# Quantised feed-forward: gate rows of all groups first, then up rows with the sigmoid stage beside them

## The diff under test

All gate products are made first, for all 8 groups; then all up products. The turned inputs of all groups stay on chip (`xqT`), so that the second pass over them needs no further turning. The gate's maxima are taken group by group from SBUF, and its global scale is made between the two passes. The sigmoid stage, its three ScalarE passes and its VectorE passes, moves into the up pass of the same block, and VectorE also takes the maxima of the up rows from SBUF there. The block ffs with its barrier goes. The ring of PSUM banks for products grows from 4 to 6. To make room, the quantised rows use one buffer instead of two, and with one of the two sigmoid buffers they lie in the memory of the untransposed weights (`w_all`), which has been read by then.

```diff
-        self.w_in = m.sb("w_in", [P, 2, IC, D])
-        self.w_d = m.sb("w_d", [P, KC, I])
+        self.w_all = m.sb("w_all", [P, 3 * IC * D])
+        self.w_in = self.w_all[:, 0:2 * IC * D].rearrange("p (n c d) -> p n c d", n=2, c=IC)
+        self.w_d = self.w_all[:, 2 * IC * D:3 * IC * D].rearrange("p (k i) -> p k i", k=KC)
...
+    return s_inv, 1 if unit is None else 2
...
-            xr = m.sb("xr", [S, G, D])
-            xq = m.sb("xq", [S, 2, G, D])
-            xqT = m.sb("xqT", [P, 2, KC, N])
-            tops = m.sb("tops", [P, 2, GROUPS, IC])
+            xr, xq = (ahead.w_all[0:S, n * G * D:(n + 1) * G * D].rearrange("p (g d) -> p g d", g=G) for n in range(2))
+            xqT = m.sb("xqT", [P, GROUPS, KC, N])
+            sig = [m.sb("sig", [P, IC, N])[:],
+                   ahead.w_all[:, 2 * G * D:2 * G * D + IC * N].rearrange("p (c n) -> p c n", c=IC)]
+            small = ahead.w_all[:, 2 * G * D + IC * N:]
+            tops_g, tops_u, tops_a = (small[:, n * GROUPS:(n + 1) * GROUPS] for n in range(3))
+            consts = small[:, 3 * GROUPS:3 * GROUPS + 2]
...
+            RING = 6
...
                 def quantise(t):
+                    rows = y_nat[:, t * G:(t + 1) * G, :]
+                    if t > 0:
+                        dve.wait_ge(s_q, t)
+                    nc.vector.tensor_scalar(xr, rows, x_inv, ROUND, ALU.mult, ALU.add).then_inc(s_xr, 1)
+                    dve.wait_ge(s_xr, t + 1)
+                    if t > 0:
+                        dve.wait_ge(s_t, KC * t)
+                    nc.vector.tensor_scalar(xq, xr, ROUND, x_scale, ALU.subtract, ALU.mult).then_inc(s_q, 1)
+
+                quantise(0)
+                for t in range(GROUPS):
+                    if t + 1 < GROUPS:
                         quantise(t + 1)
+                    dve.wait_ge(s_gate_sb, IC * (t + 1))
+                    nc.vector.tensor_reduce(tops_g[:, t:t + 1], gate[:, t], AX.XY, ALU.max,
+                                            apply_absolute_value=True).then_inc(s_top_g, 1)
+
+            s_ready, n_ready = global_scale(nc, m, block, tops_g, GROUPS, s_top_g, P, g_scale, g_inv, "g")
+
+            @block.vector
+            def _(dve):
+                def largest_up(t):
+                    dve.wait_ge(s_up_sb, IC * (t + 1))
+                    nc.vector.tensor_reduce(tops_u[:, t:t + 1], up[:, t % 3], AX.XY, ALU.max,
+                                            apply_absolute_value=True).then_inc(s_top_u, 1)
+
+                def largest(g):
+                    dve.wait_ge(s_g, g + 1)
+                    nc.vector.tensor_reduce(tops_a[:, g:g + 1], gate[:, g], AX.XY, ALU.max,
+                                            apply_absolute_value=True).then_inc(s_top_a, 1)
+
+                for g in range(GROUPS):
+                    if g:
+                        largest_up(g - 1)
+                    dve.wait_ge(s_s, g + 1)
+                    nc.vector.tensor_scalar(sig[g % 2], sig[g % 2], MOST, ROUND_16, ALU.min, ALU.add).then_inc(s_sr, 1)
+                    if g:
+                        largest(g - 1)
+                    dve.wait_ge(s_sr, g + 1)
+                    nc.vector.scalar_tensor_tensor(out=gate[:, g], in0=sig[g % 2], scalar=ROUND_16, in1=gate[:, g],
+                                                   op0=ALU.subtract, op1=ALU.mult).then_inc(s_g, 1)
+                largest(GROUPS - 1)
+                largest_up(GROUPS - 1)
+
+            global_scale(nc, m, block, tops_a, GROUPS, s_top_a, P, a_scale, a_inv, "a", unit=g_scale)
+            global_scale(nc, m, block, tops_u, GROUPS, s_top_u, P, u_scale, u_inv, "u")
...
+                storeT(0)
+                for t in range(GROUPS):
+                    for c in range(IC):
+                        if c == MIDDLE and t + 1 < GROUPS:
+                            storeT(t + 1)
+                        n = IC * t + c
+                        act.wait_ge(s_h, n + 1)
+                        nc.scalar.copy(gate[:, t, c, :], ps_h[:, n % RING, 0:N]).then_inc(s_gate_sb, 1)
+
+                def rounded(g):
+                    nc.scalar.activation(gate[:, g], gate[:, g], ACT.Identity, bias=consts[:, 0:1], scale=g_inv).then_inc(s_r, 1)
+
+                def whole(g):
+                    act.wait_ge(s_r, g + 1)
+                    nc.scalar.activation(gate[:, g], gate[:, g], ACT.Identity, bias=consts[:, 1:2]).then_inc(s_n, 1)
+
+                def sigmoids(g):
+                    act.wait_ge(s_n, g + 1)
+                    if g > 1:
+                        act.wait_ge(s_g, g - 1)
+                    nc.scalar.activation(sig[g % 2], gate[:, g], ACT.Sigmoid, scale=g_scale).then_inc(s_s, 1)
+
+                def up_kept(t, cs):
+                    for c in cs:
+                        n = IC * (GROUPS + t) + c
+                        act.wait_ge(s_h, n + 1)
+                        if c == 0 and t > 2:
+                            act.wait_ge(s_up[t % 3], 16 * (t // 3))
+                            act.wait_ge(s_top_u, t - 2)
+                        nc.scalar.copy(up[:, t % 3, c, :], ps_h[:, n % RING, 0:N]).then_inc(s_up_sb, 1)
+
+                act.wait_ge(s_const, 2)
+                act.wait_ge(s_ready, n_ready)
+                rounded(0)
+                whole(0)
+                for t in range(GROUPS):
+                    up_kept(t, range(0, 2))
+                    sigmoids(t)
+                    up_kept(t, range(2, 4))
+                    if t + 1 < GROUPS:
+                        rounded(t + 1)
+                    up_kept(t, range(4, IC))
+                    if t + 1 < GROUPS:
+                        whole(t + 1)
...
-                        sp.wait_ge(s_h_sb, NH * t + IC)
+                        sp.wait_ge(s_up_sb, IC * (t + 1))
...
+                def product(k, t, c):
+                    n = IC * (GROUPS * k + t) + c
+                    if n >= RING:
+                        done = n - RING + 1
+                        if done <= IC * GROUPS:
+                            pe.wait_ge(s_gate_sb, done)
+                        else:
+                            pe.wait_ge(s_up_sb, done - IC * GROUPS)
+                    for j in range(KC):
+                        last = nc.tensor.matmul(ps_h[:, n % RING, 0:N], w_inT[:, 1 - k, j, c * P:(c + 1) * P],
+                                                xqT[:, t, j, :], start=(j == 0), stop=(j == KC - 1))
+                    last.then_inc(s_h, 1)
+
+                rowsT(0)
+                for t in range(GROUPS):
+                    pe.wait_ge(s_t_sb, KC * t + KC)
+                    for c in range(IC):
+                        if c == MIDDLE and t + 1 < GROUPS:
+                            rowsT(t + 1)
+                        product(0, t, c)
+                for t in range(GROUPS):
+                    for c in range(IC):
+                        product(1, t, c)
```

More of the change, by code:

```diff
@@ L2701, in quantised_ffn @@
             m = Names(nc, ctx, "ffp")
-            xr = m.sb("xr", [S, G, D])
-            xq = m.sb("xq", [S, 2, G, D])
-            xqT = m.sb("xqT", [P, 2, KC, N])
-            tops = m.sb("tops", [P, 2, GROUPS, IC])
-            ps_x = m.ps("ps_x", [P, 2, 512])
-            ps_h = m.ps("ps_h", [P, 4, 512])
-            s_r, s_q, s_t, s_t_sb = m.sem("rounded"), m.sem("quantised"), m.sem("transposed"), m.sem("xT_stored")
-            s_h, s_top, s_h_sb = m.sem("hidden"), m.sem("maxima"), m.sem("hidden_stored")
+            xr, xq = (ahead.w_all[0:S, n * G * D:(n + 1) * G * D].rearrange("p (g d) -> p g d", g=G) for n in range(2))
@@ new lines, in quantised_ffn @@
+            xqT = m.sb("xqT", [P, GROUPS, KC, N])
[4 more added lines that the diff above has]
+            consts = small[:, 3 * GROUPS:3 * GROUPS + 2]
+            ps_x = m.ps("ps_x", [P, 2, 512])
+            ps_h = m.ps("ps_h", [P, 6, 512])
@@ L2710, in quantised_ffn @@
+            s_xr, s_q, s_t, s_t_sb = m.sem("x_rounded"), m.sem("quantised"), m.sem("transposed"), m.sem("xT_stored")
+            s_h, s_gate_sb, s_up_sb = m.sem("hidden"), m.sem("gate_stored"), m.sem("up_stored")
+            s_top_g, s_top_u, s_top_a = m.sem("gate_maxima"), m.sem("up_maxima"), m.sem("gated_maxima")
+            s_const, s_r, s_n, s_s, s_sr, s_g = (m.sem(n) for n in (
+                "constants", "rounded", "whole_numbers", "sigmoids", "sigmoids_rounded", "gated"))
             s_up = [m.sem(f"up{v}_in_dram") for v in range(3)]
@@ L2711, in quantised_ffn @@
             block = ctx.enter_context(nc.Block())
-            NH = 2 * IC
+            RING = 6
             MIDDLE = IC // 2
-            def groups(turn, first):
-                for i in range(first, GROUPS):
-                    turn(Turn(i, i % 2, i // 2))
+            ROUND_16 = ROUND / 65536.0
+            MOST = 65535.0 / 65536.0
             @block.vector
             def _(dve):
+                nc.vector.memset(consts[:, 0:1], ROUND).then_inc(s_const, 1)
+                nc.vector.memset(consts[:, 1:2], -ROUND).then_inc(s_const, 1)
```

(27 more changed lines are left out.)

## What the kernel has to compute

```python
def act_qdq(x):
    qmax = 2.0 ** (ACT_BITS - 1) - 1.0            # ACT_BITS = 16
    scale = jnp.maximum(jnp.max(jnp.abs(x)) / qmax, 1e-12)
    return jnp.clip(jnp.round(x / scale), -qmax - 1.0, qmax) * scale
...
x = act_qdq(x)
up = act_qdq(x @ lpbq_dequant(w_up).T)            # 256 -> 768
gate = act_qdq(x @ lpbq_dequant(w_gate).T)        # 256 -> 768
sig = fixed_qdq_u16(jax.nn.sigmoid(gate))
gate = act_qdq(gate * sig)
o = act_qdq(gate * up)
return o @ lpbq_dequant(w_down).T
```

## The kernel as it stood

| what | value |
|---|---|
| time, median of 3 runs | 2624.78 us (2624.6 to 2632.28) |
| span of the profiled execution | 2621.8 us |
| TensorE matmul busy, share of the span | 2301.1 us, 88% |
| VectorE busy | 1492.0 us, 57% |
| ScalarE busy | 1258.9 us, 48% |
| GpSimd busy | 631.1 us, 24% |

### One profiled run, no edit

How to read it: one execution, slowest core, us unless ns; L and a number is a source line. 1 busy time by engine, 2 the same in 40 slices (tenths; PEclk the granted TensorE clock), 3 DMA queues, 4 the chain that set the end, 5 groups by cost and what they waited for, 6 DMA issues and landing times. The chain is left out here.

```text
span 2621.8 us, 51884 instructions
## 1 busy us (share of the span) xinstructions
PE 2301.1 (88%) x17888; PEld 1838.9 (70%) x17888; DVE 1492.0 (57%) x2871; ACT 1258.9 (48%) x2706; POOL 631.1 (24%) x690
## 2 busy tenths in 40 slices
PE   8989999957999999929997999999999997893057
PEld 5769999946999999928884677677777675552045
DVE  5766666646111113228894666666666665545865
ACT  2223333321434343417874666666666664446744
POOL 1101111137344444445551112111211220000000
PEclk9999999957999999969998999999999998897579
DMA  2132222155899999940014555555555551010211
GB/s 84 38 92 69 68 68 68 46 167 181 273 345 343 343 344 345 297 135 4 0 22 104 128 137 130 130 138 129 129 140 129 132 133 46 38 57 0 73 34 38
DMA packets 375996, 339.28 MB, mean 129 GB/s; under 512 B 70226, under 2 KB 351852, under 8 KB 374636
## 3 DMA queue, kind: packets, MB, share of 16 engines
q1 hardware_dynamic: 311148, 294.61, 38.0%
q10 hardware_dynamic: 52480, 26.83, 4.1%
q0 software_dynamic: 12288, 16.79, 2.9%
HBM read 254.83 MB, written 83.37 MB: 129 GB/s over the span
## 5 line engine op out<-in xcount | busy, mean ns | idle before, releaser
L2298 ACT COPY rel_probT<-rel_ps_t 121x400 f32<-121x400 f32 x384 | 193.5, 504 | 172.6 <-PE rel_ps_t L2513 172.6
L2310 ACT ACTIVATE rel_prob<-rel_ps_s,rel_nmx 100x361 f32<-100x361 f32 x512 | 263.6, 576 | 2.1 <-DVE rel_nmx L2386 1.9
L2513 PE MATMUL rel_ps_t<-rel_ident,rel_prob 100*121 100x100 f32 x1536 | 239.6, 279 | 6.7 <-ACT rel_probT L2298 6.7
L2513 PEld LDWEIGHTS rel_ps_t<-rel_ident,rel_prob 100*121 100x121 f32 x1536 | 203.0, 186 | 58.3 <-issue 20.6
L1392 PEld LDWEIGHTS moe_ps_h<-moe_xeT,moe_w 128*128 128x128 f32 x2048 | 240.0, 193 | 5.1 <-issue 1.9
L1392 PE MATMUL moe_ps_h<-moe_xeT,moe_w 128*128 128x128 f32 x2048 | 240.6, 276 | 1.3 <-DVE moe_xeT L1552 1.3
L2386 DVE TENSOR_REDUCE rel_nmx<-rel_ps_s 100x2 f32<-100x722 f32 x256 | 232.7, 909 | 8.8
L1392 PE MATMUL moe_ps_y<-moe_w,moe_hT 128*128 128x256 f32 x1024 | 231.4, 379 | 0.0
L3027 PE MATMUL ffd_ps_y<-ffn_w_dT,ffd_oq 128*100 128x256 f32 x384 | 86.4, 387 | 139.8 <-DVE ffd_oq L2972 134.2
L1383 ACT ACTIVATE moe_hT<-moe_ps_h,moe_b 128x128 f32<-128x128 f32 x512 | 142.8, 376 | 137.1 <-PE moe_ps_h L1392 136.7
L1392 PEld LDWEIGHTS moe_ps_y<-moe_w,moe_hT 128*128 128x128 f32 x1024 | 189.6, 190 | 23.2
(11 more groups left out here) (430 smaller groups left out, 4942.9 us busy)
## 6 DMA issues: line engine op xcount, KB each, us to landing
moe_w<-in_L_ffn_w SPq DMA_DIRECT2D x128, 1024.0 KB
rel_scores<-rel_r_ext SPq DMA_DIRECT2D x32, 818.8 KB
rel_r_key<-rel_scores SPq DMA_DIRECT2D x32, 818.8 KB
rel_weights<-rel_prob ACTq DMA_DIRECT2D x128, 204.7 KB
rel_by_dist<-rel_weights SPq DMA_DIRECT2D x32, 393.8 KB
mut_ctx_nat<-in_ctx SPq DMA_DIRECT2D x32, 363.0 KB
mut_ctx_T<-in_ctxT SPq DMA_DIRECT2D x16, 722.0 KB
rel_ctx_T<-in_ctxT SPq DMA_DIRECT2D x32, 361.0 KB, 9.2
```

What stands on the lines that cost most here:

```text
L2298: nc.scalar.copy(probT[:, pg % 2, c], ps_pT).then_inc(s_t_sb, 1)
L2310: last = nc.scalar.activation(prob[:, t.parity, slot, :], ps_s[0:S, j, 0:L], ACT.Exp, bias=nmx[:, slot:slot + 1])
L2513: last = nc.tensor.transpose(ps_pT[:, j, :], prob[:, pt.parity, QUAD * pg + j, c * STEP:c * STEP + R], ident[0:S, 0:S])
```

## Measured

Change in run time: -1.6%.

| what | before | after |
|---|---|---|
| time, median of 4 runs each | 2627.04 us | 2586.34 us (2579.23 to 2588.62) |
| ratio after to before | | 0.9844, 95% interval 0.9821 to 0.9867 |
| span of the profiled execution | 2621.8 us | 2577.5 us |
| first product's copy to the next stage's first pass | 2250.92 to 2458.59: 207.67 us | 2247.15 to 2414.27: 167.12 us |

The kernel became faster by about 41 us, 1.6%; that is less than two per cent, but the interval lies clear of no change. The last row of the table is the stretch that the diff touches, and it accounts for the gain: 40.55 us. Behind it both kernels need 163.2 us to the end of the span (2621.8 - 2458.59 and 2577.5 - 2414.27). Ahead of it the two profiled executions differ by 3.8 us, in code that the diff leaves alone. The profiled execution of the changed kernel is the fastest of its four.

A forecast was written before the change was run, and what follows sets the result against it. Products, global scales and sigmoid stage ran in sequence; overlapped, VectorE and ScalarE set the pace. The terms end the stretch at 2423.5 instead of 2458.6 us, a gain of 35, rounded to 33: 2592 us, range 2582 to 2603.

The forecast's parts named there:

- Direction and mechanism: Sigmoid stage: half of the products, 66.8 us, go beside it and TensorE no longer sets the pace; chance of faster 0.95.
- The pace of the up pass: Up products beside the sigmoid stage: VectorE 9.4 us a group, ScalarE 9.8 at most; seven groups at 9.5 us.
- The stall in the gate half: Gate products: a group's maximum ahead of the next group's quantising on VectorE stalls TensorE by about 1 us in six groups.
- Gate half and start: Gate products to first sigmoid: products end at 2325 us with stalls, gate scale at 2330, first sigmoid done at 2339.
- The tail: After the last sigmoid, to the next stage's first pass: old 13.85 us, one more reduction and scale, 18 us.
- The rounding down: Whole gain: 35 us from the terms, rounded down to 33 as both engines run full.
- The strongest way to be slower: Sigmoid stage: a group's sigmoid and gating wait for each other, 9.8 + 9.4 us, about 2658 us; chance slower 0.03.

## Review

### Why the prediction was right, and which terms were off

The main cause of the gain is that the sigmoid stage runs beside the up products. With that overlap alone taken back, and the gate-first order, the single block, the larger ring and the turned inputs kept, TensorE stood idle again through ScalarE's 55 us, and the stretch from the first product's copy to the next stage's first pass took 209.60 us. It takes 167.12 in the changed kernel and took 207.67 in the kernel before. The overlap gives 42.5 us and the rest costs 1.9, and the sum is the 40.6 us by which the stretch became shorter. The overlap takes 64.5 us of up products off the path and puts 22 back: the sigmoid stage, slowed by the copies of up rows on ScalarE and their maxima on VectorE, takes 72.1 us instead of 54.9, ScalarE's wait of 3.8 us for the gate's scale is no longer hidden under products, and the end is 0.5 us longer; the other 0.5 us is scatter in the first three products.

**Direction and mechanism.** The prediction put half the products beside the sigmoid stage, with TensorE no longer setting the pace, and so it is. TensorE needs 8.06 us for a group of six up products; the group takes 9.00. TensorE's granted clock was 1.00 in the products of both kernels from 2256 to 2320 us, so a faster clock is not where the gain comes from. It forecast a gain of 33 us and the gain was about 41, so the size was short by a fifth; the terms below say where.

**The pace of the up pass,** in which the up products run beside the sigmoid stage. The prediction said 9.5 us a group, between 9.4 for VectorE and 9.8 at most for ScalarE. Measured is 9.00, so seven groups took 63.0 us instead of 66.5. This is the term that was mis-sized most. It added listed durations, and in a row of instructions that don't wait for each other these overlap: VectorE's passes of 2.65 us start 2.56 apart, ScalarE's copies of 0.49 start 0.38 apart. VectorE's four passes are then 1.32 + 3 x 2.56 = 9.0. The page ScalarE: Activation LUTs of the Trainium skill (section What ACT_TABLE_LOAD costs) says that back-to-back activations overlap by about 93 ns; the trace before agrees, with scaling passes of 2.37 us that are followed by the next pass after 2.28. The page Perfetto Trace Analysis of the Trainium skill (section Optimizing Scalar/DVE Operations) gives a reason, that the write-acknowledgement half of an instruction's overhead overlaps with the next instruction; the runs here show the overlap but not its cause.

That both engines are at that limit was tried from both sides. With VectorE's maximum of the up rows cut to 8 of 400 columns, VectorE waited 2.35 us in each group from the third on, and the group still took 9.0: ScalarE holds it. With one ScalarE pass cut in the same way, ScalarE ran ahead, with sigmoids 7.0 us apart at first, but VectorE's passes still took 9.0 a group and the stretch lost only 4.1 us, all of it around the first two sigmoids: VectorE holds it too.

**The stall in the gate half** (the eight groups of gate products). The prediction said that a group's maximum ahead of the next group's quantising stalls TensorE by about 1 us in six groups. Measured is 0.91: the groups came 9.68 us apart, and 8.77 with the quantising moved one group earlier. Over six groups that is 5.5 of the 5.9 us by which the stretch of that run was shorter. The change leaves that much on the table.

**Gate half and start.** The prediction had the first sigmoid end at 2339. Moved by the 3.8 us by which this execution reached the stretch earlier, it ended at 2339.3. That it fits so well is luck: the gate half was 1.4 us longer than summed and the wait for the gate scale, 3.82 us, 1.2 shorter than the 5 us it was given. The gate half came out too short because the sum took 66.8 us of listed matmul time off for 48 products, where they follow each other every 1.343 us, 64.5 in all; the stall, at 5.5 us instead of 6, gave a part of it back. The listed durations misled here as they did in the pace.

**The tail.** The prediction took the old 13.85 us and added a reduction and a scale, 18 us. Measured is 15.7, from 2398.55 to 2414.27. The old tail held 1.98 us in which VectorE was still behind when the last sigmoid ended (2444.74 to its rounding at 2446.72); ScalarE's and then VectorE's timeline of the kernel before:

```profile
2442.45 2.29 ACT L2841 ACTIVATE ffs_sig<-ffn_gate,ffn_scales 128x2400 f32<-128x2400 f32 x1
```

```profile
2446.72 1.40 DVE L2854 TENSOR_SCALAR ffs_sig<-ffs_sig 128x2400 f32<-128x2400 f32 x1
```

In the changed kernel it starts 0.05 us after that end. A tail that is carried over must be counted from where its first engine is free.

**The rounding down.** The terms gave 35 us and the forecast took 33, because both engines run full. Nothing in the rows asked for that. Full engines were the reason for the pace and already in it. With the pace (3.5 us) and the tail (2.3 us) this accounts for the gain that was missed.

**The strongest way to be slower**, sigmoid and gating of a group waiting for each other at about 19 us a group, did not come. With two sigmoid buffers, VectorE works on one group while ScalarE prepares the next, and after the second group neither engine waits. No run took a buffer away, so that the buffers are the reason is argued and not shown.

### What to carry to other kernels

Where a stage on two engines waits for a global value of one operand only, make that operand first, and let the other operand's products run under the stage: here that hid 42.5 of 64.5 us of products, and what came out was the pace of the two other engines and not of TensorE. Price a pass on a full engine by the distance between successive starts in the trace, or better by the distance at which its results are used, and not by its listed duration. Before two passes are merged on one engine, look for what now stands ahead of the producer: a 2.65 us maximum ahead of the quantising cost TensorE 0.91 us in each of six groups, and quantising one group earlier gave it back.

### What the runs showed of the hardware that was not expected

In the up pass, where ScalarE goes from passes to copies and back without a pause, its listed starts run ahead of its ends. The first sigmoid is listed with 2.29 us and the last, the same size, with 2.63; the starts are 8.96 us apart on average (2333.23 to 2395.92 over seven) and the ends 9.00. With VectorE relieved, VectorE's rounding followed the ends: it started every 9.00 us. With ScalarE's second pass cut, the listed duration grew to 2.48 us in the same way and fell back to 2.30 once ScalarE waited for TensorE. A full engine alone does not do it: VectorE's passes stayed at 2.65 us through the up pass, and ScalarE's sigmoids at 2.28 in the kernel before, through 55 us without a pause. The cause is open. The pace of ScalarE in such a stretch is read at the ends, or at the engine that uses its results.

A copy of 400 columns from PSUM to SBUF costs ScalarE 0.49 us when it stands alone and 0.38 when another follows at once (2335.43 and 2336.19 for two).
